# A recurrence of 4096 steps: inputs written into PSUM by VectorE, shorter loops, and a matmul into an unread bank per step

**Profile.** One profiled execution on the slowest core, in us unless ns is written; L12 is line 12 of the kernel. 1 busy time (PEld: TensorE's weight loads), 2 busy tenths in 40 slices (PEclk: granted clock), 3 DMA queues, 4 the chain that ended last, 5 costly groups with the idle time before them and its releaser, 6 DMA issues.

```text
span 9284.2 us, 161312 instructions
## 1 busy us (share of the span) xinstructions
PE 6900.3 (74%) x57777; PEld 3708.0 (40%) x57777; DVE 5181.2 (56%) x7980; ACT 2300.0 (25%) x6466; POOL 3654.2 (39%) x2603
## 2 busy tenths in 40 slices
PE   6888888888888888888888888887655555555555
PEld 2344344434434433443443444343344444444443
DVE  6877877777787777778777777877200000000000
ACT  1222222222222222222222222222222222222222
POOL 5545555555555555555555555545000000000000
PEclk8888888888888888888888888888655555555555
DMA  0000000000000000000000000000000000000000
GB/s 12 11 16 10 10 14 11 10 10 16 10 10 14 11 10 10 16 10 10 16 10 10 11 15 10 10 16 10 19 22 15 22 22 22 22 15 22 22 22 15
DMA packets 149624, 133.95 MB, mean 14 GB/s; under 512 B 16024, under 2 KB 116512, under 8 KB 149280
## 3 DMA queue, kind: packets, MB, share of 16 engines
q1 hardware_dynamic: 149280, 128.43, 4.5%
HBM read 78.07 MB, written 50.33 MB: 14 GB/s over the span
## 4 chain that ended last, share of the span: by engine, by line
PE 38%; issue 32%; DVE 22%; ACT 3%; DMA 2%; POOL 1%; DVEq 1%; SPq 0%; ACTq 0%; POOLq 0%
PE ps L743 6%; PE ps L535 5%; PE ps L780 5%; PE ps L622 4%; DVE prod_d L1056 3%; DMA out<-hs 2%; PE ps L810 2%; DVE win L1142 2%; PE ps L699 2%; PE ps L593 2%; DVE win L1274 1%; PE ps L683 1%; PE ps L742 1%; DVE rden L1098 1%; DVE win L1263 1%
## 5 line engine op out<-in xcount | busy, mean ns | idle before, releaser
L309 PE MATMUL ps<-hs,v_rec 128*32 128x8 f32 x32768 | 1221.7, 212 | 1168.1 <-ACT hs L333 1055.4
L482 POOL TENSOR_TENSOR prod_p<-q,k_pad 128x512 f32<-128x512 f32 x768 | 1236.5, 1639 | 626.6 <-PE ps L622 617.0
L309 PEld LDWEIGHTS ps<-hs,v_rec 128*32 128x32 f32 x32768 | 832.5, 141 | 1568.8 <-ACT hs L333 1391.9
L283 DVE TENSOR_SCALAR hs<-hs,tiny 128x512 f32<-128x512 f32 x64 | 45.7, 716 | 2510.4 <-DMA hs<-wx_scratch 1545.7
L333 ACT ACTIVATE hs<-ps 128x8 f32<-128x8 f32 x4096 | 728.1, 178 | 1948.3 <-PE ps L309 1948.3
L349 POOL TENSOR_TENSOR hs<-hs 128x512 f32<-128x512 f32 x64 | 97.1, 1517 | 2579.6 <-ACT hs L333 2579.6
L1263 DVE TENSOR_TENSOR ev<-ps,v_pad 128x512 f32<-128x512 f32 x1280 | 838.4, 685 | 378.0 <-PE ps L699 377.0
L780 PE MATMUL ps<-win,wproj 128*128 128x512 f32 x1152 | 710.5, 702 | 317.4 <-DVE win L1274 314.8
L699 PE MATMUL ps<-eT,spread 120*128 120x512 bf16 x1600 | 612.4, 443 | 385.5 <-DVE win L1263 371.1
L470 POOL TENSOR_TENSOR rs<-var,minus_half 128x4 f32<-128x4 f32 (+1 forms) x256 | 307.4, 1201 | 1410.4 <-DVE var L1027 1374.2
L1056 DVE TENSOR_TENSOR prod_d<-q,k_pad 128x512 f32<-128x512 f32 x832 | 743.5, 924 | 7.2 <-ACT q L871 6.9
(11 more groups left out here) (205 smaller groups left out, 12205.2 us busy)
## 6 DMA issues: line engine op xcount, KB each, us to landing
xh<-x_halo SPq DMA_DIRECT2D x64, 384.0 KB, 3.3
xres<-x_halo SPq DMA_DIRECT2D x64, 256.0 KB, 3.4
xb_scratch<-xb SPq DMA_DIRECT2D x64, 256.0 KB, 3.6
wx_scratch<-wx SPq DMA_DIRECT2D x64, 256.0 KB, 2.0
hs<-wx_scratch SPq DMA_DIRECT2D x32, 512.0 KB, 6.9
hs<-xb_scratch SPq DMA_DIRECT2D x32, 512.0 KB, 4.4
out<-hs SPq DMA_DIRECT2D x32, 512.0 KB, 6.4
ok<-valid SPq DMA_DIRECT2D x64, 20.0 KB, 1.7
```

Source lines behind the costliest of these rows:

```text
L309: m = pe.matmul(ps[32 * g:32 * g + 32, h, IMGS * j:IMGS * (j + 1)], v_rec[:, 32 * g:32 * g + 32], prev, start=False, stop=True, skip_group ...
L482: pl.tensor_tensor(rows(prod_p[:, n % POOL_RING, :]), rows(q[:]), head_shift(k_pad, SEQ[BY_POOL[n]]), ALU.mult).then_inc(S["prod_pool"], 1)
```

**Starting point.**

| | before |
|---|---|
| time, median of 3 runs | 9281.25 us (9274.39 to 9289.20) |
| span of the profiled execution | 9284.2 us |
| TensorE busy | 6900.3 us (74%) |
| VectorE busy | 5181.2 us (56%) |
| ScalarE busy | 2300.0 us (25%) |
| GpSimd busy | 3654.2 us (39%) |
| recurrence matmuls (L309), mean of one of 32768 | 212 ns |
| sigmoid (L333), mean of one of 4096 | 178 ns |

**Task.**

```python
def _L1_ffn_ref(x, W, V, gamma, beta):
    B, T, H = (x.shape[0], x.shape[1], W.shape[0])      # 8, 4096, 128
    Wx = jnp.einsum('bti,hi->bth', x, W)
    flat = Wx.reshape(B * T, H)
    mean = jnp.mean(flat, axis=0)
    var = jnp.var(flat, axis=0)
    Wx = ((flat - mean) * jax.lax.rsqrt(var + BN_EPS) * gamma + beta).reshape(B, T, H)
    Vt = V.T
    def step(yt, wx_t):
        yt = jax.nn.sigmoid(wx_t + yt @ Vt)
        return (yt, yt)
    y0 = jnp.zeros((B, H), dtype=Wx.dtype)
    _, ys = jax.lax.scan(step, y0, jnp.swapaxes(Wx, 0, 1))
    return jnp.swapaxes(ys, 0, 1)
...
    # --- layer 0 ---
    x = x + _L0_conv_ref(_ln_c(x), ...)
    t = _to_tokens(x)
    t = t + _L0_ffn_ref(_ln_t(t), ...)
    x = _from_tokens(t, x)
    # --- layer 1 ---
    x = x + _L1_conv_ref(_ln_c(x), L1_conv_weight)
    t = _to_tokens(x)
    t = t + _L1_ffn_ref(_ln_t(t), L1_ffn_W, L1_ffn_V, L1_ffn_gamma, L1_ffn_beta)
    x = _from_tokens(t, x)
    return x
```

**Modification.** VectorE now writes the scaled inputs straight into PSUM, a quarter block (32 steps, 256 columns) at a time into one of two banks; the matmuls with the identity that copied `z` are gone. Two matmuls of zeros with `start=True` ahead of the recurrence prepare these banks. `z` and `y` shrink: `z` is no longer kept in SBUF, and `y` is a ring of two quarters. The loops of TensorE and ScalarE hold 64 steps instead of 128, and `head_slot` fixes the place in the instruction stream at which each loop's first instruction is loaded. GpSimd adds residuals by quarters. After each step TensorE issues one more matmul: bf16, 128 x 128 weights (`ident_b`), 512 columns of `spread`, into PSUM bank 7, which nothing reads.

```diff
...
 DVE_ROWS = NB - POOL_ROWS
 
 BLK = 128
-HBLK = BLK // 2
-PIECES = 8
+QBLK = 32
+QUARTERS = BLK // QBLK
+PAIR = 2 * QBLK
 
 
...
         n = IMGS * BLK
         wxr, xbr, outb = [hs[:].rearrange("p a b n -> p (a b n)")[:, k * n:(k + 1) * n]
                           .rearrange("p (b t) -> p b t", t=BLK) for k in range(3)]
-        z, y = [hs[:].rearrange("p a b n -> p (a b n)")[:, k * n:(k + 1) * n]
-                .rearrange("p (h t b) -> p h t b", h=2, b=IMGS) for k in (3, 4)]
+        y = hs[:].rearrange("p a b n -> p (a b n)")[:, 3 * n:3 * n + PAIR * IMGS]\
+            .rearrange("p (h t b) -> p h t b", h=2, b=IMGS)
+        scan_fill = hs[:].rearrange("p a b n -> p (a b n)")[:, 4 * n:4 * n + QBLK * IMGS]
 
         ps = ctx.enter_context(nc.psum_tensor("ps", [P, 8, 512], F32))
         psA = ps[:, 0:2, :]
...
         psR = ps[:, 4:7, :]
         psY = ps[:, 6, :]
         psF = ps[:, 7, :]
+        psZ = ps[:, 0:2, 0:QBLK * IMGS]
 
...
-            bn_step bn_v bn_rs z_loaded z_ready z_used step_mm y_ready res_loaded out_ready out_stored""".split()
+            bn_step bn_v bn_rs z_loaded z_ready z_bits fill_ready step_mm y_ready res_loaded out_ready out_stored""".split()
         S = {n: sem(n) for n in names}
         block = ctx.enter_context(nc.Block())
 
...
             a = a.rearrange("p (b t) -> p b t", b=IMGS)
             return (a[:, :, BLK:] if ahead else a)[:, :, bass.ds(at, BLK)]
 
+        def steps_loop(eng, first, last):
+            return nc.Fori(first, last, engines=[eng.engine], head_slot={eng.engine: 0})
...
         def scan_dve(ve):
 
-            def half(n, h):
-                ve.wait_ge(S["z_loaded"], 16 * (n + 1))
-                ve.tensor_scalar(z[:, h], wxr[:, :, HBLK * h:HBLK * (h + 1)].rearrange("p b t -> p t b"),
+            def quarter(n, c):
+                ve.tensor_scalar(psZ[:, c % 2, :].rearrange("p (t b) -> p t b", b=IMGS),
+                                 wxr[:, :, QBLK * c:QBLK * (c + 1)].rearrange("p b t -> p t b"),
                                  tiny[:, 4:5], tiny[:, 5:6], ALU.mult, ALU.add).then_inc(S["z_ready"], 1)
-            half(0, 0)
-            half(0, 1)
+            ve.wait_ge(S["z_loaded"], 16)
+            ve.wait_ge(S["z_bits"], 2)
+            quarter(0, 0)
+            quarter(0, 1)
+            for c in range(2, QUARTERS):
+                ve.wait_ge(S["y_ready"], (c - 1) * QBLK + 1)
+                quarter(0, c)
             if n_blocks > 1:
                 with ve.Fori(1, n_blocks) as n:
-                    for h in range(2):
-                        ve.wait_ge(S["z_used"], 2 * n + h - 1)
-                        half(n, h)
+                    ve.wait_ge(S["z_loaded"], 16 * (n + 1))
+                    for c in range(QUARTERS):
+                        ve.wait_ge(S["y_ready"], (n * QUARTERS + c - 1) * QBLK + 1)
+                        quarter(n, c)
 
         def scan_pe(pe):
 
-            def preload(h, piece):
-                c = piece * PIX // PIECES
-                m = pe.matmul(ps[:, h, c:c + PIX // PIECES], ident[:],
-                              z[:, h].rearrange("p t b -> p (t b)")[:, c:c + PIX // PIECES],
-                              start=piece == 0, stop=True, skip_group_check=True)
-                if piece == PIECES - 1:
-                    m.then_inc(S["z_used"], 1)
-            def steps(n, h, last):
-                every = HBLK // PIECES
-                for j in range(HBLK):
-                    pe.wait_ge(S["y_ready"], (2 * n + h) * HBLK + j + 1)
-                    prev = y[:, h, j - 1, :] if j else y[:, 1 - h, HBLK - 1, :]
+            pe.wait_ge(S["fill_ready"], 1)
+            pe.wait_ge(S["wx_ready"], n_chunks)
+            for h in range(2):
+                pe.matmul(psZ[:, h, :], ident[:], scan_fill, start=True, stop=True, skip_group_check=True)\
+                    .then_inc(S["z_bits"], 1)
+            def steps(n, h):
+                for j in range(QBLK):
+                    if j == 0:
+                        pe.wait_ge(S["z_ready"], 2 * n + h + 1)
+                    pe.wait_ge(S["y_ready"], (2 * n + h) * QBLK + j + 1)
+                    prev = y[:, h, j - 1, :] if j else y[:, 1 - h, QBLK - 1, :]
                     for g in range(4):
-                        m = pe.matmul(ps[32 * g:32 * g + 32, h, IMGS * j:IMGS * (j + 1)], v_rec[:, 32 * g:32 * g + 32],
+                        m = pe.matmul(psZ[32 * g:32 * g + 32, h, IMGS * j:IMGS * (j + 1)], v_rec[:, 32 * g:32 * g + 32],
                                       prev, start=False, stop=True, skip_group_check=True)
                     m.then_inc(S["step_mm"], 1)
-                    if j % every == every // 2 and not last:
-                        if j == every // 2:
-                            pe.wait_ge(S["z_ready"], 2 * n + h + 2)
-                        preload(1 - h, j // every)
-            pe.wait_ge(S["y_ready"], 1)
-            pe.wait_ge(S["z_ready"], 1)
-            for piece in range(PIECES):
-                preload(0, piece)
-            if n_blocks > 1:
-                with pe.Fori(0, n_blocks - 1) as n:
-                    steps(n, 0, False)
-                    steps(n, 1, False)
-            steps(n_blocks - 1, 0, False)
-            steps(n_blocks - 1, 1, True)
+                    pe.matmul(ps[:, 7, :], ident_b[:], spread[:, 0:4, :], start=True, stop=True, skip_group_check=True)
+            with steps_loop(pe, 0, n_blocks * BLK // PAIR) as n:
+                steps(n, 0)
+                steps(n, 1)
 
         def scan_act(ac):
             def steps(n, h, first):
                 if not first:
                     ac.wait_ge(S["out_ready"], 2 * n + h - 1)
-                for j in range(HBLK):
-                    ac.wait_ge(S["step_mm"], (2 * n + h) * HBLK + j + 1)
-                    ac.activation(y[:, h, j, :], ps[:, h, IMGS * j:IMGS * (j + 1)], ACT.Sigmoid).then_inc(S["y_ready"], 1)
+                for j in range(QBLK):
+                    ac.wait_ge(S["step_mm"], (2 * n + h) * QBLK + j + 1)
+                    ac.activation(y[:, h, j, :], psZ[:, h, IMGS * j:IMGS * (j + 1)], ACT.Sigmoid).then_inc(S["y_ready"], 1)
             steps(0, 0, True)
             steps(0, 1, True)
-            if n_blocks > 1:
-                with ac.Fori(1, n_blocks) as n:
-                    steps(n, 0, False)
-                    steps(n, 1, False)
+            with steps_loop(ac, 1, n_blocks * BLK // PAIR) as n:
+                steps(n, 0, False)
+                steps(n, 1, False)
 
         def scan_pool(pl):
 
+            pl.memset(scan_fill, 0.0).then_inc(S["fill_ready"], 1)
             pl.memset(y[:, 1], 0.0).then_inc(S["y_ready"], 1)
 
             def add(n):
                 pl.wait_ge(S["res_loaded"], 16 * (n + 1))
-                for h in range(2):
-                    pl.wait_ge(S["y_ready"], (2 * n + h + 1) * HBLK + 1)
-                    pl.tensor_tensor(outb[:, :, HBLK * h:HBLK * (h + 1)], xbr[:, :, HBLK * h:HBLK * (h + 1)],
-                                     y[:, h].rearrange("p t b -> p b t"), ALU.add).then_inc(S["out_ready"], 1)
+                for c in range(QUARTERS):
+                    pl.wait_ge(S["y_ready"], (QUARTERS * n + c + 1) * QBLK + 1)
+                    pl.tensor_tensor(outb[:, :, QBLK * c:QBLK * (c + 1)], xbr[:, :, QBLK * c:QBLK * (c + 1)],
+                                     y[:, c % 2].rearrange("p t b -> p b t"), ALU.add).then_inc(S["out_ready"], 1)
             add(0)
             if n_blocks > 1:
                 with pl.Fori(1, n_blocks) as n:
```

More of the change, by code:

```diff
@@ L252, in dram_block, with load_wx, load_res @@
             return (a[:, :, BLK:] if ahead else a)[:, :, bass.ds(at, BLK)]
+        def steps_loop(eng, first, last):
+            return nc.Fori(first, last, engines=[eng.engine], head_slot={eng.engine: 0})
         def scan_sp(sp):
-            def load_wx(halves, at, ahead):
-                sp.wait_ge(S["z_ready"], halves)
+            def load_wx(quarters, at, ahead):
+                sp.wait_ge(S["z_ready"], quarters)
                 sp.dma_start(wxr, dram_block(wx_dram, at, ahead)).then_inc(S["z_loaded"], 16)
-            def load_res(halves, at, ahead):
-                sp.wait_ge(S["out_ready"], halves)
+            def load_res(quarters, at, ahead):
+                sp.wait_ge(S["out_ready"], quarters)
                 sp.dma_start(xbr, dram_block(xb_dram, at, ahead)).then_inc(S["res_loaded"], 16)
@@ L270, in scan_sp @@
                     at = sp.snap(n * BLK)
-                    halves = sp.snap(n * 2 + 2)
-                    load_wx(halves, at, True)
-                    load_res(halves, at, True)
+                    quarters = sp.snap(n * QUARTERS + QUARTERS)
+                    load_wx(quarters, at, True)
+                    load_res(quarters, at, True)
                     store(at)
-            sp.wait_ge(S["out_ready"], 2 * n_blocks)
+            sp.wait_ge(S["out_ready"], QUARTERS * n_blocks)
             store((n_blocks - 1) * BLK)
```

**Effect.** The kernel now needs 5.0% more time.

The changed kernel takes 9746.22 us (median of 4 runs, 9741.39 to 9753.84) against 9282.94 us before: 1.0501 times as long, 95% interval 1.0486 to 1.0516. It is slower by 463 us.

The account below looks back on a forecast made before the run. The prediction took the recurrence, 4096 dependent steps handed between TensorE and ScalarE, as what the change acts on. Savings of 127 + 102 + 176 = 405 us, less about 15, gave 8890 us, range 8800 to 9100.

Parts of the forecast that it names:

- The step that failed: In the recurrence: TensorE, busy nearly without pause, is granted 1.00 through most of it, saving 4096 x 0.043 = 176 us.
- the savings: In the recurrence: preloads of inputs removed, 127 us, and idleness at the loop's turn gone, 102 us; together 229 us.
- its step of 0.55 us: In the recurrence: at a granted clock of 1.00 the recurrence matmuls shorten and a step lasts about 0.55 us, an estimate.
- the 15 us: In the recurrence: about 15 us taken off the summed 405 us for new waits and cold steps.
- The rival that came true: In the recurrence: clock stays at 1.2 GHz, added matmul takes about 0.43 us, step 0.74, about 9660 us; slower, chance 0.15.
- Copying the inputs by matmuls: In the recurrence: preloads in one step in eight are removed, 0.25 x 508 = 127 us saved.
- the stalls at the loop's turn: At the turn of TensorE's 128-step loop: the idleness on "issue" is taken as gone, 31 x 3.3 = 102 us saved.

**Why the prediction was wrong.**

**The main cause.** The 512-column matmul added to each step ran at 1.2 GHz and held up the next step's recurrence matmuls, so that every step took 0.767 us instead of 0.593; without it the kernel took 9046.19 us instead of 9746.22. The granted clock stayed at 0.50 over all 3139 us of the recurrence, although TensorE was busy 3134 of them. The recurrence of the changed kernel meets TensorE at the low clock, after stretches of waiting. Windows just ahead of it (us, busy PE, PEld, DVE, ACT, POOL, then PEclk, DMA share, GB/s):

```profile
6570.00:6580.00 10.00, 6.02 (x12) 2.81 (x13) 1.33 (x3) 1.08 (x2) 1.01 (x1) 0.50 0.07 26
6580.00:6590.00 10.00, 5.24 (x10) 2.37 (x10) 3.91 (x7) 1.88 (x2) 1.05 (x3) 0.50 0.16 54
```

**The step that failed** is "I expect that TensorE, then busy nearly without pause, is granted 1.00": it read the clock from the busy share alone. The trace of the kernel before held a warning that was not used:

```profile
3030.00:3040.00 10.00, 4.27 (x29) 3.48 (x30) 9.29 (x23) 0.20 (x1) 10.00 (x9) 0.67 0.00 0
3040.00:3050.00 10.00, 8.23 (x23) 3.91 (x22) 8.04 (x13) 0.59 (x1) 8.07 (x7) 0.50 0.00 0
3050.00:3060.00 10.00, 10.00 (x34) 4.97 (x33) 5.43 (x9) 1.59 (x2) 7.85 (x7) 0.81 0.00 0
3060.00:3070.00 10.00, 8.39 (x30) 3.76 (x28) 9.12 (x11) 1.22 (x2) 9.45 (x6) 1.00 0.00 0
```

TensorE was busy 8.23 us of 10 at a clock of 0.50, behind a stretch with much waiting, and 8.39 of 10 at 1.00, behind a stretch without any. Nearly the same busy share stood at either clock, so it could not carry the forecast. In the third line a stretch that was busy throughout did raise the clock, as the forecast expected of the recurrence; in the recurrence it did not happen. Why it did not there, and did with four added matmuls per step, stays open: the runs show which work was followed by a rise, not what in it counts.

**What the step took for granted** was one answer to the question of the clock; the runs show two. With four added matmuls in each of the first 128 steps, and then one per step as in the change, the clock rose within the first steps and stayed at 1.00 for the 3968 steps that had one, and the kernel took 8916.12 us. With four in the first 64 steps only, and a pause of 1.88 us right behind them, the clock fell back within a few steps and the kernel took 9780.75 us. So the forecast clock was that of a state which the loop can hold and which the changed kernel did not enter. That the pause caused the fall is the likeliest reading, but that run also had half as many steps with four, so it is not isolated.

**Luck.** That 8916 us lies 0.3% from the forecast 8890 is in part luck. The first 128 steps took 1.15 us instead of 0.545, about 77 us more, so that the loop by itself at 1.00 would come to about 8840 us, an estimate. The forecast was some 50 us above that: it put the savings 13 us too low, its step of 0.55 us, for which it gave no working, was 0.005 us too long, and no run shows the 15 us that it took off the savings for waits and cold steps.

**The rival that came true.** Slower by a clock that stays low was named, at a step of 0.74 us and 9660 us, with a chance of 0.15. The step measured 0.767. The rival put the matmul's 0.43 us end to end behind the 0.30 us of the recurrence matmuls; in the trace it starts 0.23 us into the step, and the next recurrence matmul starts 0.54 us later (8000.58 to 8001.11). So the matmul cost 0.174 us a step, 712 us in all, and not 610; with 242 us saved instead of 229 that leaves 89 us, close to the 86 us by which 9660 was too low.

**What was right.** Copying the inputs by matmuls and the stalls at the loop's turn were put at 127 + 102 = 229 us; the change without the added matmul gained 242 us (0.974 times, 0.9724 to 0.9756). The counts were slightly off: 504 steps carry a copy, not 508, and 30 turns stall, not 31, which makes 4 us. The stall at the loop's turn, 3.60 us of idleness before, is gone, and the instruction queue moved 18 packets instead of 330. The Trainium skill, "Runtime: NRT & Kernel Launch", section "Instruction fetch mechanics", gives TensorE's instruction memory 2048 instructions; the trace agrees, in that the loop with 1152 matmul and load instructions no longer stalls where the one with 2112 did. The change also fixed the place of the loop's first instruction, and no run tells the two apart. The step at full clock was put at 0.55 us and measured 0.545 in the kernel that held that clock: from the first recurrence matmul to the sigmoid 0.31 us instead of 0.36.

**Rivals that fell.** With dense data in place of the identity and the zeros and ones the kernel took 9758.34 us at a clock of 0.50, so those data are not what kept the clock low. With 256 columns it took 9052.57 us at a step of 0.593 us, so half of the columns were free, and what costs is only the part that outlasts the sigmoid. With four matmuls in every step the clock was 1.00 and the kernel took 11321.47 us, a step of 1.15 us: by then the added work itself sets the step.

**What to carry to other kernels.**

Work that is added to hide in an engine's idle time has to be sized at the clock that the stage is granted. Here it cost nothing up to the arrival of the next state, and in full beyond it: 256 columns were free, 512 cost 700 us. When a change is meant to keep a clock high, look at the clock with which the stage begins and at every pause in it, not only at the busy share of the loop; here a raised start took the kernel from 9746 to 8916 us with the loop unchanged. Take such a change apart before judging it: the PSUM inputs and the shorter loop were a gain of 242 us that the loss from the added matmul covered up.

**What the runs showed of the hardware that was not expected.**

- TensorE was busy 3134 of 3139 us, and was granted 0.50 throughout.
- The same loop ran at 0.50 for 3139 us in one kernel and at 1.00 for over 2100 us in another that differs only in the first 192 steps; the two were not run side by side. In the second, a pause of 0.84 us among the steps with four added matmuls left the clock at 1.00, as did one of 1.16 us in the kernel that has four in every step; in a further one, a pause of 1.88 us with one added matmul per step behind it was followed by the fall.
- The higher clock shortens a step whose recurrence matmuls have 8 columns by only 0.048 us of 0.593, as the mean recurrence matmul goes from 212 to 187 ns; the sigmoid's 177 ns and the hand-overs stay.

In the kernel whose clock held, behind step 128 (groups by line: busy us, mean ns, idle before):

```profile
L324 PE MATMUL ps<-hs,v_rec 128*32 128x8 f32 x30956 | 961.8, 187 | 2.8
L343 ACT ACTIVATE hs<-ps 128x8 f32<-128x8 f32 x3870 | 685.0, 177 | 1425.1 <-PE ps L324 1425.1
```

And the pause among its steps with four, on the timeline:

```profile
6671.95 1.04 PE L329 MATMUL ps<-spread,ident_b 128*128 128x512 bf16 x4
6673.83 0.25 PE L324 MATMUL ps<-hs,v_rec 128*32 128x8 f32 x8 [0.84 <-ACT hs L343]
```
